# Attention probabilities transposed as 64-row halves of two quads at a time instead of as whole 128-row tiles of one

### What does this kernel compute?

```python
def _attn(x, ctx, Wq, Wk, Wv, Wo, bo):
    q = (x @ Wq).reshape(b, n, HEADS, DHEAD)
    k = (ctx @ Wk).reshape(b, m, HEADS, DHEAD)
    v = (ctx @ Wv).reshape(b, m, HEADS, DHEAD)
    sim = jnp.einsum('bihd,bjhd->bhij', q, k) * scale
    attn = jax.nn.softmax(sim, axis=-1)
    out = jnp.einsum('bhij,bjhd->bihd', attn, v).reshape(b, n, INNER)
    return out @ Wo + bo
...
x = _attn(_ln(x, g1, be1), _ln(x, g1, be1), ...) + x
x = _attn(_ln(x, g2, be2), context, ...) + x
...
```

### What was edited?

A burst now transposes two quads. Every head's 128 queries are cut in two halves of 64 rows, and each half is transposed by itself, the lower rows into bank `pT_ps[0]`, the upper rows into `pT_ps[1]`, so that a bank holds 64 queries of eight heads. Two evacuations follow, one for each bank, each writing its 64 queries of both quads. The bursts stand where the later of the two transposes stood; ScalarE's order is changed to match. The wait ahead of a burst is now a wait followed by a semaphore increment of its own.

```diff
@@ -190,6 +190,10 @@
         def flat(bank):
 
             return bank[:, :, :].rearrange("p a b -> p (a b)")
+
+        def halves(bank):
+
+            return bank[:, :, :].rearrange("p (q a) (b s) -> p q (a b) s", q=2, s=64)
 
         score_ps = [psum(f"score_ps{i}", [128, 4, 128]) for i in range(3)]
         pT_ps = [psum(f"pT_ps{i}", [128, 4, 128]) for i in range(2)]
@@ -269,6 +273,7 @@
         hid_ready = sem("hid_ready")
         pool_held = sem("pool_held")
         dve_held = sem("dve_held")
+        pe_held = sem("pe_held")
         stored = sem("stored")
 
         block = ctx.enter_context(nc.Block())
@@ -505,9 +510,12 @@
                 e.then_inc(exp_ready, 1)
 
             def evacuate_pT(Q, q, keys):
-                act.wait_ge(pT_in_psum, Q + 1)
-                nc.scalar.activation(pT[0:keys, q % 4, :, :], pT_ps[q % 2][0:keys, :, :], ACT.Copy)\
-                    .then_inc(pT_ready, 1)
+
+
+                act.wait_ge(pT_in_psum, Q + 2)
+                for half in range(2):
+                    nc.scalar.activation(pT[0:keys, q % 4:q % 4 + 2, :, half * 64:half * 64 + 64],
+                                         halves(pT_ps[half])[0:keys, :, :, :], ACT.Copy).then_inc(pT_ready, 1)
 
             def first_group(a):
 
@@ -528,7 +536,6 @@
                 v(2)
                 v(3)
                 evacuate_pT(Q, 0, a.keys)
-                evacuate_pT(Q + 1, 1, a.keys)
                 exponentials(Q + 3, 3, a.keys)
 
             def attention(a, nxt):
@@ -546,25 +553,22 @@
                             evacuate_v(b, a.number * 32 + (g + 1) * 4 + i, 1 - par, i, y_ps)
 
                     exponentials(Q + 4, 4, a.keys)
+                    qk(0)
                     evacuate_pT(Q + 2, 2, a.keys)
-                    qk(0)
-                    evacuate_pT(Q + 3, 3, a.keys)
                     v(0)
                     exponentials(Q + 5, 5, a.keys)
                     qk(2)
 
                     exponentials(Q + 6, 6, a.keys)
+                    qk(4)
                     evacuate_pT(Q + 4, 4, a.keys)
-                    qk(4)
-                    evacuate_pT(Q + 5, 5, a.keys)
                     exponentials(Q + 7, 7, a.keys)
 
                     if on:
                         exponentials(Q + 8, 8, b.keys)
                     v(1)
+                    qk(6)
                     evacuate_pT(Q + 6, 6, a.keys)
-                    qk(6)
-                    evacuate_pT(Q + 7, 7, a.keys)
                     if on:
                         exponentials(Q + 9, 9, b.keys)
                     v(2)
@@ -573,7 +577,6 @@
                         exponentials(Q + 10, 10, b.keys)
                         v(3)
                         evacuate_pT(Q + 8, 8, b.keys)
-                        evacuate_pT(Q + 9, 9, b.keys)
                         exponentials(Q + 11, 11, b.keys)
 
                 with act.Fori(0, NG // 2 - 1) as p:
@@ -986,10 +989,16 @@
                 m.then_inc(scores_ready, 2)
 
             def transpose_probs(Q, q, keys):
-                pe.wait_ge(probs_ready, Q + 1)
-                for h in range(4):
-                    m = nc.tensor.transpose(pT_ps[q % 2][0:keys, h, :], probs[:, q % 4, h, 0:keys], ident[:, :])
-                m.then_inc(pT_in_psum, 1)
+
+
+                hold(pe, probs_ready, Q + 2, pe_held)
+                for odd in range(2):
+                    for h in range(4):
+                        for half in range(2):
+                            rows = slice(half * 64, half * 64 + 64)
+                            m = nc.tensor.transpose(halves(pT_ps[half])[0:keys, odd, h, :],
+                                                    probs[rows, q % 4 + odd, h, 0:keys], ident[rows, rows])
+                m.then_inc(pT_in_psum, 2)
 
             def weigh_values(a, n, q, par, v_before, odd_before):
 
@@ -1057,7 +1066,6 @@
                 v(3)
                 transpose_rows(a.stage, 1, n + CH // 2)
                 transpose_probs(Q, 0, a.keys)
-                transpose_probs(Q + 1, 1, a.keys)
 
             def attention(a, nxt):
                 def group(g, par, last_pair, last):
@@ -1083,22 +1091,20 @@
 
                     scores(a, n + 2, 2, par)
                     weigh_values(a, n, 0, par, v_after, odd_after)
-                    transpose_probs(Q + 2, 2, a.keys)
                     if on:
                         pe.wait_ge(hT_ready, a.stage * NG + g + 2)
                         if last:
                             pe.wait_ge(w_split, (nxt.number + 1) * W_PARTS)
                     qk(0, 1)
-                    transpose_probs(Q + 3, 3, a.keys)
+                    transpose_probs(Q + 2, 2, a.keys)
                     qk(1, 1)
                     v(0, 0)
                     qk(2, 1)
 
                     scores(a, n + 3, 3, par)
                     weigh_values(a, n + 1, 2, par, v_after, odd_after + counts)
+                    qk(4, 2)
                     transpose_probs(Q + 4, 4, a.keys)
-                    qk(4, 2)
-                    transpose_probs(Q + 5, 5, a.keys)
                     qk(3, 2)
                     plain = isinstance(b, FeedForward) and not b.gated
                     if plain:
@@ -1117,7 +1123,6 @@
                     weigh_values(a, n + 2, 4, par, v_after, odd_after + (min(3 * counts, CH // 2)))
                     v(1, 1)
                     qk(6, 3)
-                    transpose_probs(Q + 6, 6, a.keys)
                     qk(7, 3)
                     if isinstance(b, FeedForward):
                         pe.wait_ge(y_taken, y_before + 2)
@@ -1126,7 +1131,7 @@
                         pe.wait_ge(exp_ready, Q + 6)
                         hidden_chunk(b, 0, 2, 0)
                         hidden_chunk(b, 0, 3, 0)
-                    transpose_probs(Q + 7, 7, a.keys)
+                    transpose_probs(Q + 6, 6, a.keys)
                     v(2, 1)
 
                     if on:
@@ -1154,7 +1159,6 @@
                             hidden(b, 1, 1)
                         return
                     transpose_probs(Q + 8, 8, b.keys)
-                    transpose_probs(Q + 9, 9, b.keys)
                     if not last_pair:
                         transpose_rows(a.stage, g + 2, odd_after + CH // 2)
                     else:
```

### What did one profiled run look like?

The page is one execution under the profiler, slowest core; times in us unless marked ns, Lnnn a source line. Parts: engine busy times, 40 slices in busy tenths (PEclk is TensorE's granted clock), DMA queues, the critical chain, the costliest instruction groups (busy, mean ns, idle before and its releaser), DMA issues.

```text
span 3154.4 us, 90565 instructions
## 1 busy us (share of the span) xinstructions
PE 3016.8 (96%) x29824; PEld 2677.2 (85%) x29824; DVE 2048.2 (65%) x5124; ACT 2296.1 (73%) x9236; POOL 1195.7 (38%) x1324
## 2 busy tenths in 40 slices
PE   6999998889899999999999999999899999999998
PEld 6888887777788888888888888888888888888888
DVE  5666666677766666666666666666666666666665
ACT  5777767767767777767777667777577777677775
POOL 3333354434433333443333333333333333333332
PEclk9999999999999999999999999999999999999999
DMA  3000000000000000000000000000000000000000
GB/s 103 0 3 2 0 1 11 0 27 9 17 18 1 20 9 0 25 8 0 21 8 17 8 9 15 13 1 17 16 1 20 9 0 18 15 0 1 1 0 14
DMA packets 39454, 36.19 MB, mean 11 GB/s; under 512 B 13008, under 2 KB 33744, under 8 KB 39088
## 3 DMA queue, kind: packets, MB, share of 16 engines
q1 hardware_dynamic: 39216, 33.14, 3.9%
HBM read 32.09 MB, written 1.05 MB: 11 GB/s over the span
## 4 chain that ended last, share of the span: by engine, by line
PE 61%; ACT 19%; DVE 9%; issue 8%; POOL 1%; DVEq 1%; DMA 0%; ACTq 0%; POOLq 0%; SPq 0%
ACT probs L503 15%; PE y_ps L1017 11%; PE score_ps L982 9%; PE o_ps L1003 8%; PE pT_ps L991 8%; DVE negmax L726 4%; PE qk_ps L940 3%; PE o_ps L940 3%; PE qk_ps L941 3%; PE o_ps L941 3%; PE o_ps L942 2%; PE qk_ps L942 2%; ACT pT L509 2%; PE y_ps L940 2%; ACT v_sb L493 2%
## 5 line engine op out<-in xcount | busy, mean ns | idle before, releaser
L503 ACT ACTIVATE probs<-score_ps,negmax 128x128 f32<-128x128 f32 (+1 forms) x3584 | 1268.7, 381 | 651.9 <-DVE negmax L726 620.8
L409 POOL TENSOR_TENSOR probs<-probs,rinv 128x480 f32<-128x480 f32 (+1 forms) x896 | 910.1, 1016 | 1692.7 <-DVE rinv L731 1692.7
L503 ACT ACTIVATION_READ_ACCUMULATOR probs<-score_ps,negmax 128x1 f32 x3584 | 801.2, 224 | 0.0
L726 DVE TENSOR_REDUCE negmax<-score_ps 128x4 f32<-128x480 f32 (+1 forms) x896 | 595.6, 666 | 30.1 <-issue 18.6
L991 PE MATMUL pT_ps<-ident,probs 128*128 128x128 f32 (+1 forms) x3584 | 539.2, 278 | 25.6 <-POOL probs L409 25.0
L982 PE MATMUL score_ps<-qkT 64*128 64x120 f32 (+3 forms) x7168 | 522.4, 285 | 31.9 <-ACT probs L503 24.5
L509 ACT ACTIVATE pT<-pT_ps 120x512 f32<-120x512 f32 (+1 forms) x896 | 529.8, 615 | 23.1 <-PE pT_ps L991 16.9
L982 PEld LDWEIGHTS score_ps<-qkT 64*128 64x128 f32 (+1 forms) x7168 | 438.3, 188 | 119.3 <-issue 48.2
L1003 PE MATMUL o_ps<-pT,v_sb 120*64 120x128 f32 (+3 forms) x7168 | 490.7, 279 | 7.9 <-ACT pT L509 7.5
L991 PEld LDWEIGHTS pT_ps<-ident,probs 128*128 128x128 f32 (+1 forms) x3584 | 400.4, 139 | 95.1 <-issue 46.3
L731 DVE RECIPROCAL rinv<-sums 128x4 f32<-128x4 f32 x896 | 157.4, 176 | 487.5 <-ACT probs L503 483.0
(11 more groups left out here) (111 smaller groups left out, 4657.5 us busy)
## 6 DMA issues: line engine op xcount, KB each, us to landing
w_raw<-L_xattn_w_qkv SPq DMA_DIRECT2D x12, 512.0 KB, 4.6
w_raw<-L_xattn_w_kv SPq DMA_DIRECT2D x8, 384.0 KB, 5.3
wo_sb<-L_xattn_w_sa_o SPq DMA_DIRECT2D x8, 256.0 KB
w_raw<-L_xattn_w_q SPq DMA_DIRECT2D x4, 512.0 KB, 3.6
wo_sb<-L_xattn_w_ca_o SPq DMA_DIRECT2D x8, 256.0 KB
obias<-out_biases SPq DMA_DIRECT2D x1, 1408.0 KB, 12.3
w_raw<-L_xattn_Wq SPq DMA_DIRECT2D x2, 512.0 KB, 4.7
wo_sb<-L_xattn_Wo SPq DMA_DIRECT2D x4, 256.0 KB
```

Of the source, the lines that this page charges most:

```text
L409: nc.gpsimd.tensor_tensor(p, p, r, ALU.mult).then_inc(probs_ready, 1)
L503: e = nc.scalar.activation(probs[:, q % 4, h, 0:keys], score_bank(q)[:, h, 0:keys], ACT.Exp, bias=negmax[:, q % 4, h:h + 1], accum_out=sum ...
L726: nc.vector.tensor_reduce(negmax[:, q % 4, :], score_bank(q)[:, :, 0:keys], AX.X, ALU.max, negate=True).then_inc(negmax_ready, 1)
```

### What were the times without the change?

| | before |
|---|---|
| time, median of 3 | 3154.26 us (3152.23 to 3156.79) |
| profiled execution's time, span | 3156.33 us, 3154.4 us |
| PE busy / weight loads busy | 3016.8 us (96%) / 2677.2 us (85%) |
| ACT / DVE / POOL busy | 2296.1 (73%) / 2048.2 (65%) / 1195.7 us (38%) |
| chain that ended last | PE 61%, ACT 19%, DVE 9%, issue 8%, POOL 1% |
| L991 transposes of probabilities | x3584, busy 539.2 us, mean 278 ns |
| L991 weight loads | x3584, busy 400.4 us, mean 139 ns |
| L509 evacuations of `pT_ps` | x896, busy 529.8 us, mean 615 ns |
| L982 scores / L1003 weighting | x7168 each, busy 522.4 / 490.7 us |
| TensorE clock granted | 9 tenths or more in all 40 slices |

### What did the forecast say?

The prediction took TensorE to bound the kernel. Per pair of quads 0.87 - 0.44 - 0.24 = 0.19 us saved, 85 us over 448, about half passed on, 45 us: 3110 us, range 3055 to 3235.

### Did it help?

The edit cost 0.98% of the run time.

The changed kernel takes 3184.85 us (3183.95 to 3186.77), 1.0098 times the time before (3155.07 us), 95% interval 1.0086 to 1.011: about 30 us slower. The profiled span is 3185.0 us.

What follows compares the result with a forecast made beforehand.

Steps and rivals of the forecast that it cites:

- TensorE bounds the kernel, at 96% busy: Whole kernel: TensorE's matmuls are busy for 96% of the span and 61% of the chain that ended last, ScalarE 19%.
- A pair of halves every 0.055 us: Transpose burst on TensorE: overlapping halves with 64 moving columns follow every 0.055 us, 0.44 us for a burst.
- The feared case: Loads in the bursts hold each pair at 0.11 us: nothing saved, 108 us added, 3262 us; slower given 0.33.
- Two shape changes cost 0.24 us: A burst between full projections on TensorE adds two changes of the array's shape, about 0.12 us each.
- 0.19 us less per pair of quads: TensorE's net saving per burst: 0.87 - 0.44 - 0.24 us, 85 us over 448 pairs of quads.
- with no loss at either end: Before the change, eight transposes between projections take 0.87 us, 109 ns each, with nothing lost entering or leaving.
- The exponentials start later, half the gain is passed on: On ScalarE both evacuations come after the whole burst, delaying the exponentials; about half the gain remains, 45 us.
- The wait for the later quad's probabilities stays where it was: Ahead of a burst, the wait for the later quad's probabilities keeps its place; no size of its own given.

### Why was the prediction wrong?

The forecast was 3110 us, faster; measured were 3184.85 us against 3155.07, slower by about 1%. The time lies inside the stated range, but on the other side of no change, and the reason given for a slower kernel was another. The changed kernel cuts each transpose of 128 rows in two of 64, gathers two quads (of four heads each) in one burst, and copies both banks after it. Between two weightings of the values lies a stretch; a group of two sequences has four.

**The main cause.** The loss comes from joining two quads under one count and one wait, not from the work of the half tiles. With whole tiles in the same joint burst the kernel took 3228.85 us; with a wait, a count and a copy for each quad in the same places 3158.12 us; with only the copies made late 3206.48 us. Beside these runs the kernel before took 3153.63 to 3153.66 us. So the places cost 4.5 us, the late copies 48.4 us, the joint wait with its separate increment 22.4 us, and the halves give 44.0 us back: together the 31 us that separate 3184.85 from 3153.63 us. As the halves are laid out here each bank holds queries of both quads, so neither bank can be copied before the whole burst has ended: the late copies belong to this layout. Halves with copies that are not late were not tried.

**How late copies cost time.** Just before the last stretch of a group ScalarE idles until the burst has ended and then makes two copies of 0.6 us in a row ahead of the exponentials of a quad of the next group (quad 9). VectorE takes the inverse sum of quad 9 before the maximum of quad 10, so the exponentials of quad 10 come later too, then the copy of the values, then the output projection. All of these start 0.27 to 0.29 us later against the weighting, and the stretch grows from 6.36 to 6.65 us. Putting VectorE's maximum ahead of the inverse sum in the changed kernel cut that chain: the stretch fell to 6.17 us and the kernel to 3146.48 us. In the four stretches of a group the losses and gains were -0.20, +0.16, -0.03 and +0.29 us; the first two belong to a wait of TensorE for ScalarE's evacuation of a projection chunk, 0.23 us before and 0.25 us after in two groups of five, which moved from the first stretch to the second.

**Step by step.**

- "TensorE bounds the kernel, at 96% busy": too coarse. With whole tiles in joint bursts, an extra 0.35 us of work on TensorE (one pair of halves ahead of each burst) lengthened the last stretch of a group by nothing (6.84 against 6.83 us), and the third by all of it (6.36 against 6.01). With joint bursts, one stretch in four runs at the pace of ScalarE and VectorE. A sign of it was there before the change: TensorE waited 0.23 us for the copy of the values in that stretch.
- "A pair of halves every 0.055 us": nearly right, it is 0.061 us. The feared case, loads that hold every pair at 0.11 us, did not come; the outcome was slower for another reason.
- "Two shape changes cost 0.24 us": right in kind, too small. One pair of halves ahead of the whole tiles cost 0.35 us where TensorE set the pace, 0.29 us without the pair itself. The Trainium skill, TensorEngine Tiling (Array Packing), Key Properties, says that a change of tiling mode drains the engine; a cost at each change agrees with that.
- "0.19 us less per pair of quads": wrong, and the mis-sized term of the sum. In the stretch where TensorE waits for nothing it was 0.04 us. Eight pairs and two changes are 8 x 0.061 + 0.29 = 0.78 us, where the forecast had 0.68 us. And eight whole transposes, for which it had 0.87 us "with no loss at either end", cost 0.79 us in that stretch, because the projection behind them starts sooner after the last transpose than another transpose would.
- "The exponentials start later, half the gain is passed on": the step on which the result turned. The mechanism was seen, but as a discount on a gain. It was a loss of its own: with whole tiles the late copies alone cost 48 us, more than the 44 us that the halves gave, and the joint wait came on top.
- "The wait for the later quad's probabilities stays where it was": true of the later quad, but the earlier quad's four transposes, which could run while GpSimd was at the later one, now wait too. TensorE's idle time for GpSimd rose from 25.6 to 59.4 us. Most of the rise lies in the two thin attentions, from 14 to 42 us. They took 11.2 us longer in all, and separate waits took 11.8 us off them with whole tiles. Part of this can be the clock's: in the second thin attention the mean granted clock was 0.98 before and 0.93 after, 0.96 with joint bursts of whole tiles and 1.00 with a wait and a copy for each quad. In the full-width attentions, in which 17.0 us of the loss lie, the mean clock after the change was 0.99 or 1.00 in each.

### What carries over to other kernels?

When two units of work are merged into one burst to make an engine faster, count what the consumers lose first: the first half of the result becomes visible only with the last, both copies land in one lump on an engine with a fixed order, and the producer is waited for in full. Busy shares do not show this: take the stretch between two fixed points, and ask in each one which engine's work ends the last wait. And a narrower tile of the array is to be charged for its entry and its exit: at 0.29 us for both, a burst of eight whole transposes of 0.109 us, each replaced by a pair of 0.061 us, is hardly long enough to earn it.

### What did the runs show of the hardware?

- Changing between the whole array and 64-row tiles and back cost 0.29 us together (one pair added ahead of a burst of whole tiles: 0.35 us, less 0.061 us for the pair); 0.09 us of it shows at the entry (0.21 us from the projection's last matmul to the first pair, against 0.12 us for a whole transpose).
- Half transposes on opposite row halves, each with its own load of 120 or 128 columns, ran one pair per 0.061 us. The Trainium skill, TensorE: Matmul & The Clock Gate, LDWEIGHTS (loading the stationary operand), puts a load, in ns, at its number of columns divided by 1.2, and says that the rows don't matter. By that 128 columns take about 107 ns, an estimate from the page. The trace differs: a load record of a transpose lasts 135 to 137 ns, and yet the loads of one pair followed those of the pair before by 0.061 us on the same rows, so neither length is the pace. That rows don't matter agrees: the loads' median is 135 ns with 64 rows and 137 ns with 128.
- The mean granted clock of TensorE differed between the kernels in the second thin attention: 0.98 before, with TensorE busy for 90% of it, 0.93 after, with 84%, and 1.00 with whole tiles and a wait and a copy for each quad, with 88%.
- Copies that write runs of 64 elements cost ScalarE no more than contiguous ones, 615 ns mean in both kernels.
